# Decoder layer on eight cores: rebuilt order of the merge and the queries, one query quarter a step later, and the output weights' remainders on GpSimd

## The edit

Six edits, all of order or of placement:

- The last chunk of `merge` stands directly behind the first three, ahead of the first transposes, with ScalarE's and VectorE's orders to match; `q_half(0, 0)` comes after all four transposes.
- In the cross loop, the queries of blocks 4 to 7 are cut: two quarters, then the scores of step k + 5, then the third quarter, and the fourth in step k + 1. Their rounding and remainder move a step later.
- The last class of keys projects its keys before its values, and its values are transposed after the tile's probabilities.
- In steps with j == 2 the FFN tile's transpose and its remainder come before the context product and the inversion; block 6 is normalised at j == 2.
- The remainders of the output weights (`wo`) move from VectorE to GpSimd (`wo_rest`), and GpSimd's four additions of the cross-attention's bias stand at steps 6, 9, 13, 17 instead of 8 to 11.
- In the tail, ScalarE writes the rounded part of the adapter's activations with a second activation; VectorE's cast is gone, and `output(2)` comes before `split_a(1)`.

```diff
@@ -318,7 +318,10 @@
...
         QUERY_STEPS = {(n - 2) * GH - 1 if n > 3 else max(FIRST_QUERIES): n for n in range(3, NG)}
+        SPREAD_QUERIES = {k: n for k, n in QUERY_STEPS.items() if n > 3}
+        LATE_QUERIES = {k + 1: n for k, n in SPREAD_QUERIES.items()}
         OUT_STEPS = {(STRIDE + 1) * GH + 1 + i: i for i in range(QT)}
+        NORMALISE_STEPS = {n * GH + (2 if n == NG - 2 else GH - 1): n - 1 for n in range(1, NG)}
         FFN_LN_STEPS = {k + 5: FFN_LN + i for k, i in OUT_STEPS.items()}
...
@@ -345,7 +348,7 @@
...
-        XB_STEPS = {2 * GH + i: CROSS_LN + QT + i for i in range(QT)}
+        XB_STEPS = {k: CROSS_LN + QT + i for i, k in enumerate((6, 9, 13, 17))}
...
@@ -420,9 +423,13 @@
...
                 pe.wait_ge(cls_lo, QUARTERS * (r + 1))
-                class_project(r, 1, "cvT")
-                class_project(r, 0, "ck")
-                class_values(r)
+                if r == STRIDE - 1:
+                    class_project(r, 0, "ck")
+                    class_project(r, 1, "cvT")
+                else:
+                    class_project(r, 1, "cvT")
+                    class_project(r, 0, "ck")
+                    class_values(r)
...
@@ -644,14 +651,14 @@
...
             merge(2)
+            merge(3)
             pe.wait_ge(ident_in, 16)
             transpose_z(0)
-            merge(3)
             transpose_z(1)
             bias_row()
-            q_half(0, 0)
             transpose_z(2)
             transpose_z(3)
+            q_half(0, 0)
             bias_columns()
...
@@ -680,6 +687,8 @@
...
                 transpose_p(i)
+                if CLASS_STEPS.get(i) == STRIDE - 1:
+                    class_values(STRIDE - 1)
                 if i == TT - 2:
...
@@ -706,15 +715,17 @@
...
                     k = n * GH + j
-                    if k + AHEAD < NH:
+                    if k + AHEAD < NH and k not in SPREAD_QUERIES:
                         cross_scores(k + AHEAD, (0,))
                     scores_by_key(n, j)
-                    if k + AHEAD < NH:
+                    if k + AHEAD < NH and k not in SPREAD_QUERIES:
                         cross_scores(k + AHEAD, (1,))
...
                         sums(n - 1)
+                    if j == 2 and k in CROSS_LN_STEPS:
+                        transpose_z(CROSS_LN_STEPS[k])
                     if j == 2 and n >= 1:
...
@@ -723,9 +734,13 @@
...
                         queries(3, FIRST_QUERIES[k])
-                    elif k in QUERY_STEPS:
-                        queries(QUERY_STEPS[k])
-                    if k in CROSS_LN_STEPS:
+                    elif k in SPREAD_QUERIES:
+                        queries(SPREAD_QUERIES[k], range(0, 2))
+                        cross_scores(k + AHEAD)
+                        queries(SPREAD_QUERIES[k], range(2, KC - 1))
+                    elif k in LATE_QUERIES:
+                        queries(LATE_QUERIES[k], range(KC - 1, KC))
+                    if j != 2 and k in CROSS_LN_STEPS:
                         transpose_z(CROSS_LN_STEPS[k])
...
@@ -822,7 +837,7 @@
...
             for r in range(STRIDE):
-                units.filled(sp, "ck", r)
+                units.filled(sp, "ck" if r < STRIDE - 1 else "cvT", r)
                 if r + 1 < STRIDE:
...
@@ -904,6 +919,11 @@
...
+            def wo_rest(c):
+                pool.wait_ge(wo_hi, c + 1)
+                nc.gpsimd.tensor_tensor(wo[:, LO, c, :], wo_raw[:, LO, c, :], wo[:, HI, c, :].bitcast(FP32), ALU.subtract
+                                        ).then_inc(wo_lo, 1)
+
             def w1_rest(i, c):
...
@@ -961,6 +981,8 @@
...
                         add_bias(XB_STEPS[k])
+                    if k in WO_STEPS:
+                        wo_rest(WO_STEPS[k])
                     if k in W1_STEPS:
...
@@ -1027,17 +1049,27 @@
...
-            def class_all(r):
+            def class_vT(r):
                 src = units.filled(act, "cvT", r)[:, 0:KEYS]
...
                                      ).then_inc(units.s_free("cvT", r), 1)
+
+            def class_keys(r):
                 src = units.filled(act, "ck", r)[:, 0:KEYS]
...
                                      ).then_inc(units.s_hi("ck", r), 1)
+
+            def class_all(r):
+                if r == STRIDE - 1:
+                    class_keys(r)
+                    class_vT(r)
+                else:
+                    class_vT(r)
+                    class_keys(r)
...
@@ -1114,18 +1146,18 @@
...
             m_round(2)
+            m_round(3)
             ln_apply(0)
-            m_round(3)
+            merged(0)
             ln_apply(1)
+            merged(1)
+            ln_apply(2)
+            merged(2)
+            merged(3)
             z_hi(0)
-            merged(0)
-            merged(1)
-            merged(2)
             z_hi(1)
-            merged(3)
-            ln_apply(2)
+            ln_apply(3)
             nc.scalar.copy(bias_row_sb[0:2, :], units.filled(act, "bias_row")[0:2, :]).then_inc(units.s_free("bias_row"), 1)
-            ln_apply(3)
             z_hi(2)
...
@@ -1185,8 +1217,10 @@
...
                         ctx_hi(CONTEXT_STEPS[k])
-                    if k in QUERY_STEPS:
-                        cross_q(QUERY_STEPS[k])
+                    if k == max(FIRST_QUERIES):
+                        cross_q(3)
+                    elif k in LATE_QUERIES:
+                        cross_q(LATE_QUERIES[k])
                     if k in WO_STEPS:
...
@@ -1215,8 +1249,9 @@
...
             for blk in range(NBLK):
-                nc.scalar.activation(af[:, blk, :], units.filled(act, "a", blk), ACT.Relu, bias=ba_dn
-                                     ).then_inc(units.s_free("a", blk), 1)
+                src = units.filled(act, "a", blk)
+                nc.scalar.activation(a_hl[:, blk, :], src, ACT.Relu, bias=ba_dn).then_inc(a_hi, 1)
+                nc.scalar.activation(af[:, blk, :], src, ACT.Relu, bias=ba_dn).then_inc(units.s_free("a", blk), 1)
...
@@ -1252,11 +1287,6 @@
...
-            def rest_of_rows(rounded, raw, dst, c, done):
-                dve.wait_ge(rounded, c + 1)
-                nc.vector.tensor_tensor(dst[:, LO, c, :], raw[:, LO, c, :], dst[:, HI, c, :].bitcast(FP32), ALU.subtract
-                                        ).then_inc(done, 1)
-
             def m_rest(k):
...
@@ -1280,6 +1310,10 @@
...
                                                ALU.add, ALU.subtract).then_inc(units.s_free("ck", r), 1)
+                if r < STRIDE - 1:
+                    class_values(r)
+
+            def class_values(r):
                 src = units.filled(dve, "cv", r)[:, 0:KT * P].rearrange("p (c d) -> p c d", d=P)
...
@@ -1417,9 +1451,8 @@
...
             def split_a(blk):
+                dve.wait_ge(a_hi, blk + 1)
                 units.left(dve, "a", blk)
-                nc.vector.tensor_copy(a_hl[:, blk, :], af[:, blk, :]).then_inc(a_hi, 1)
-                dve.wait_ge(a_hi, blk + 1)
                 nc.vector.tensor_tensor(a_hl[R:P, blk, :], af[R:P, blk, :], a_hl[R:P, blk, :].bitcast(FP32),
...
@@ -1444,17 +1477,17 @@
...
             nc.vector.tensor_tensor(bq_hl[:, :, LO], bq, bq_hl[:, :, HI].bitcast(FP32), ALU.subtract).then_inc(bq_split, 1)
+            merged(0)
+            merged(1)
+            ln_stats(3)
+            merged(2)
+            merged(3)
             z_lo(0)
-            merged(0)
-            ln_stats(3)
-            merged(1)
-            merged(2)
             z_lo(1)
-            merged(3)
             ln_stats(4)
-            ln_stats(5)
             z_lo(2)
             z_lo(3)
+            ln_stats(5)
             nc.vector.tensor_reduce(key_bias[:, :], units.filled(dve, "key_bias")[:, 0:2 * KC].rearrange(
...
@@ -1528,24 +1563,30 @@
...
                     k = n * GH + j
-                    if k + AHEAD < NH:
+                    if k - 1 in LATE_QUERIES:
+                        maxima(k + AHEAD, (0,))
+                        cross_q(LATE_QUERIES[k - 1])
+                        maxima(k + AHEAD, (1,))
+                    elif k + AHEAD < NH and k not in SPREAD_QUERIES:
                         maxima(k + AHEAD, (0, 1) if k > 0 else (1,))
-                    if k - 1 in CROSS_LN_STEPS:
+                    if k - 1 in CROSS_LN_STEPS and j != 3:
                         z_lo(CROSS_LN_STEPS[k - 1])
-                    if k - 1 in QUERY_STEPS:
-                        cross_q(QUERY_STEPS[k - 1])
+                    if k in CROSS_LN_STEPS and j == 2:
+                        z_lo(CROSS_LN_STEPS[k])
+                    if k - 1 == max(FIRST_QUERIES):
+                        cross_q(3)
                     if j == 2 and n >= 1:
                         invert(n - 1)
-                    if j == 3 and n >= 1:
-                        normalise(n - 1)
+                    if k in NORMALISE_STEPS:
+                        normalise(NORMALISE_STEPS[k])
                     if k - 1 in OUT_STEPS:
...
                         ln_stats(FFN_LN_STEPS[k + 3])
-                    if k - 1 in WO_STEPS:
```

(5 more changed lines are left out.)

## The computation

```python
x = x + self_attention(layernorm(x))           # x (4, 1024, 512), causal, one head of 512
x = x + cross_attention(layernorm(x), ctx)     # 16 heads of 32; head h sees the keys s with (s - h) % 4 == 0
x = x + ffn(layernorm(x))
# ffn: base = z @ W_base + b_base
#      h = relu(z @ Wd1[e] + bd1[e]); recon = h @ Wd2[e] + bd2[e]       for 8 autoencoders e
#      idx = argmin_e mean((recon - z) ** 2)                            for each batch
#      out = base + relu(z @ Wa_down[idx] + ba_down[idx]) @ Wa_up[idx] + ba_up[idx]
```

## The kernel as it stood

| | |
|---|---|
| time, median of 3 runs | 370.3 us (370.09 to 392.57) |
| the profiled execution's own time | 370.13 us |
| its span on the slowest core (5) | 368.3 us |
| spans of the eight cores | 364.4 to 368.3 us |
| PE busy | 356.2 us, 97% |
| DVE busy | 258.8 us, 70% |
| ACT busy | 169.9 us, 46% |
| POOL busy | 133.6 us, 36% |

### Its profile

One profiled execution on the slowest core, in us unless ns is written; L12 is line 12 of the kernel. 1 busy time (PEld: TensorE's weight loads), 2 busy tenths in 40 slices (PEclk: granted clock), 3 DMA queues, 4 the chain that ended last, 5 costly groups with the idle time before them and its releaser, 6 DMA issues.

```text
span 368.3 us, 5331 instructions; the slowest of 8 cores (364.4 to 368.3 us)
## 1 busy us (share of the span) xinstructions
PE 356.2 (97%) x1926; PEld 283.4 (77%) x1926; DVE 258.8 (70%) x457; ACT 169.9 (46%) x317; POOL 133.6 (36%) x149
## 2 busy tenths in 40 slices
PE   8799999999999999999899999999999999999994
PEld 8588888988988887775665676458888888887983
DVE  1685755574584749888999478646799987768754
ACT  3588324353233611476556424727064754656410
POOL 4247641200010008255997746415715200000170
PEclk9999999999999999999999999999999999999999
DMA  7970031420504552044442331051200000000013
GB/s 194 319 218 0 4 142 44 124 62 2 184 3 130 162 144 65 14 100 120 121 115 61 99 104 31 1 174 57 71 0 0 3 0 3 0 0 0 6 40 116
DMA packets 12860, 27.91 MB, mean 76 GB/s; under 512 B 2273, under 2 KB 4450, under 8 KB 11682
## 3 DMA queue, kind: packets, MB, share of 16 engines
q1 hardware_dynamic: 12754, 27.17, 25.5%
q0 software_dynamic: 80, 0.39, 0.4%
HBM read 19.04 MB, written 2.10 MB: 57 GB/s over the span
## 4 chain that ended last, share of the span: by engine, by line
PE 76%; DVE 11%; DMA 5%; POOL 3%; issue 2%; SPq 1%; ACT 1%; POOLq 0%; DVEq 0%; ACTq 0%
PE psum L367 45%; PE psum L603 12%; PE psum L496 4%; DVE cmx L1338 4%; PE psum L527 3%; PE psum L546 3%; PE psum L568 2%; DMA f_v<-in_s_wqk 2%; PE psum L375 2%; PE psum L556 2%; POOL xs L891 2%; DMA wv<-p 1%; DMA f_expert<-in_expert_rows,row 1%; DVE zt L1257 1%; DVE stats L1235 1%
## 5 line engine op out<-in xcount | busy, mean ns | idle before, releaser
L1338 DVE TENSOR_REDUCE cmx<-psum 128x2 f32<-128x512 f32 x64 | 42.3, 681 | 11.8 <-PE psum L527 11.4
L1083 ACT ACTIVATE f_v<-psum 128x512 f32<-128x512 f32 x64 | 34.7, 596 | 22.9 <-PE psum L546 22.9
L1391 DVE SCALAR_TENSOR_TENSOR f_zt<-psum,smalls,f_v 128x512 f32<-128x512 f32 x64 | 43.3, 742 | 0.0
L864 POOL TENSOR_SCALAR rstd<-mv 128x1 f32<-128x1 f32 x24 | 5.9, 246 | 101.4 <-DVE mv L1237 100.8
L899 POOL TENSOR_TENSOR f_pt<-f_v 128x512 f32<-128x512 f32 x24 | 31.3, 1313 | 18.5 <-PE psum L556 10.1
L1108 ACT ACTIVATE f_zt<-f_zt 128x1024 f32<-128x1024 f32 x32 | 33.5, 1052 | 1.3 <-DVE f_zt L1391 1.3
L527 PEld LDWEIGHTS psum<-keys,wv 97*128 97x128 f32 x128 | 21.9, 189 | 15.4 <-issue 8.3
L1101 ACT ACTIVATE f_p<-psum,smalls 128x512 f32<-128x512 f32 x16 | 11.0, 688 | 49.1 <-PE psum L367 49.1
L367 PE MATMUL psum<-zt,q 128*128 128x256 f32 (+3 forms) x192 | 33.5, 329 | 0.0
L367 PEld LDWEIGHTS psum<-zt,q 128*128 128x128 f32 x192 | 29.4, 189 | 2.6
L527 PE MATMUL psum<-keys,wv 97*128 97x256 f32 x128 | 27.3, 299 | 2.5 <-DVE cmx L1338 1.4
(11 more groups left out here) (155 smaller groups left out, 707.5 us busy)
## 6 DMA issues: line engine op xcount, KB each, us to landing
f_cwq<-in_classes SPq DMA_DIRECT2D x4, 1024.0 KB, 7.1
xs<-in_x SPq DMA_DIRECT2D x8, 256.0 KB, 10.1
wv<-p SPq DMA_DIRECT2D x16, 128.0 KB, 2.5
wv<-inv SPq DMA_DIRECT2D x16, 128.0 KB, 2.5
f_v<-in_s_wqk SPq DMA_DIRECT2D x3, 512.0 KB, 8.3
f_wv<-in_s_wvT SPq DMA_DIRECT2D x1, 1024.0 KB, 13.2
cross_keys<-inv SPq DMA_DIRECT2D x4, 256.0 KB, 6.8
keys<-cross_keys SPq DMA_DIRECT2D x4, 256.0 KB, 3.4
```

The costliest lines, as they stand in the source:

```text
L1083: nc.scalar.activation(cpT[:, n % 2, j, c, :], stps[:, c, :], ACT.Exp, scale=cross_scale).then_inc(cp_done, 1)
L1338: nc.vector.tensor_reduce(cmx[:, k // 2 % 4, at:at + 2], sps[:, s, :].rearrange("p (a n) -> p a n", a=2), AX.X, ALU.max).then_inc(cmax_don ...
L1391: nc.vector.scalar_tensor_tensor(diff[:, u % 2, c, :], units.filled(dve, "rec", u, c), b2[:, e, c:c + 1], zf[:, blk, c, :], ALU.add, ALU.s ...
```

## Forecast, written ahead of the run

The prediction took TensorE to bound the kernel, with only its waits to win: 0.5 (start) + 1.3 (remainders) + 0.3 (transpose), about 2 us of 370.3. It forecast 368.4 us, range 366.6 to 370.8.

## On the chip

Run time went down by 0.56%.

The changed kernel takes 368.4 us (median of 5 runs, lowest 367.96), the kernel before 370.32 us (median of 5, lowest 370.09). The ratio is 0.9944, with a 95% interval of 0.9925 to 0.9963: 2 us faster, 0.56%. In some executions the cores of one die run at a lower granted clock and the time is some per cent longer; medians here are of all runs, ratios and their intervals leave those out. In a later set of runs, beside new runs of before, the ratio was 0.9940 (0.9911 to 0.997). The profiled execution took 367.96 us, with a span of 366.2 us on its slowest core (7); the other cores lie between 364.1 and 365.9 us.

A forecast was written before the change was run, and what follows sets the result against it.

The forecast's parts named there:

- the largest term of the sum: Cross loop: output weights' remainders leave VectorE for GpSimd, giving back 1.0 to 1.4 us, entered as 1.3 us.
- Nothing but TensorE's waits can be won: Whole kernel: TensorE is busy 356.2 of 368.3 us and no matmul is removed, so only its waits can be won back.
- The first stage gives 0.5 us: Start: TensorE's wait for the merge's last chunk, behind a normalisation on ScalarE, should vanish; the longer 1.5 us wait stays.
- The output weights' remainders on GpSimd give 1.0 to 1.4 us: Cross loop: about 6 us of remainders leave VectorE, which holds TensorE up for 1.4 us; 1.0 to 1.4 us returns.
- GpSimd's sums would stay in time: Cross loop: GpSimd takes the remainders in steps cleared of its bias additions, so its sums were expected without delay.
- The transpose ahead of the inversion gives a few tenths late in the loop: Late in the cross loop: moving the transpose ahead of the inversion gives a few tenths, entered as 0.3 us.
- The cut queries give zero: Cross loop: later stacking keeps or lengthens a 1.0 us wait, cutting relieves the steps around it; taken as zero.
- The price that the prediction named: Cross loop: the late query quarter delays stacking by 1 to 2 us; TensorE's 1.0 us wait remains or grows by up to 1 us.
- the slower case: Cross loop: later stacking stalls TensorE 1 us at each of four cut blocks against a 1 us gain: 373.5 us; no separate chance.
- The tail gives nothing: Tail: ScalarE's second activation, 0.69 us, replaces VectorE's 0.70 us cast ahead of the same subtraction, so nothing is gained.

## Looking back

### Why the prediction was right, and what in it was not

The forecast was 368.4 us with a range of 366.6 to 370.8. The measured time is the same 368.4 us, but the largest term of the sum did not come, and edits that had been taken at nothing or left out made up for most of it. The main cause of the outcome: no work left TensorE, which is busy for 97% of the span; four stretches lost some of its waits. With only the first stage's order changed the kernel ran at 0.9978 of before, with all but that at 0.9967; the product, 0.9945, is the whole change's 0.9944.

- **Nothing but TensorE's waits can be won.** Right. TensorE's busy time is 356.2 us before and 356.9 after on the slowest cores, and the stretch from the last block's sums to the loss takes 104.03 us in both.
- **The first stage gives 0.5 us**, the wait for the last chunk of the merged weights. About right in size: changed alone it gave 0.22% (0.07% to 0.37%), about 0.8 us, and the three last chunks then ran as one piece of 36 matmuls. Right in mechanism: the wait for the last chunk stood on seven of the eight cores before, 0.35 to 1.03 us, and on the average core it is 0.66 to 0.72 us in the three profiles with the old order and at most 0.09 us in four with the new one. A wait of some 0.36 us for a normalised tile came in place of one of 0.19 us, so about 0.5 us is what the profiles show; the rest of the 0.8 us lies within the interval.
- **The output weights' remainders on GpSimd give 1.0 to 1.4 us.** This step failed. Moved alone, together with the spread bias additions, they made the kernel slower: 370.84 us against 369.61, ratio 1.0034 (1.002 to 1.0048). The prediction had taken the 1.4 us from the profile of the slowest core, of which 0.9 us was a single wait that core 0 of the same execution did not have. An ordinary core waited 1.0 us for the maxima before and 0.9 us with the remainders moved: 0.1 us was won. The prediction had also said that GpSimd's sums would stay in time. They did not: TensorE waited 0.6 us for GpSimd's addition of probabilities with the move alone and 1.1 us on every core of the changed kernel, a wait that the kernel before did not have; four operations of 1.29 us each had been put into the stream that feeds those sums. GpSimd's bias additions moved with the remainders in every kernel, so what their new places do alone was not tried.
- **The transpose ahead of the inversion gives a few tenths late in the loop.** Right. Two waits of 0.25 and 0.33 us, on every core before and still there with the remainders moved alone, became one of 0.30 us. The loop of the kernel with this edit and whole queries takes 91.40 us, against 91.78 us for the same loop without it.
- **The cut queries give zero.** This step failed as well, in the kernel's favour. With the remainders on GpSimd, the cross-attention's loop took 91.40 us with whole queries, and 90.58, 90.74 and 90.98 us in three profiles with cut ones (medians of the cores). The waits for the maxima shrank from 0.9 us to 0.2 us on an ordinary core, and it was the cut that took them away, on top of the 0.1 us of the moved remainders. The price that the prediction named is there but small: in the three profiles with cut queries TensorE waits for stacked queries on four, five and eight of eight cores, 0.2 to 1.3 us each, against four cores and 0.2 to 1.0 us before. The waits lie at one of the four blocks, not at all four (one of 0.24 us apart), so the slower case did not come; its own terms, four waits of 1 us less a gain of 1 us, give 373.3 us, not the 373.5 stated.
- **Both edits of the loop together** gave little, 91.01 us before and 90.58 to 90.98 after, as neither pays without the other. The remainders moved alone cost 0.8 us of the loop. The cut queries with the remainders on VectorE took 91.67 us, with 2.8 us of waits for the maxima on an ordinary core, and 5 us more on two cores of eight. Those two cores show a danger that the move takes away and that was seen beside the cut queries only: with whole queries and the remainders on VectorE, no core of 16 in two profiles took more than 1.77 us. A subtraction of two SBUF operands, 0.68 us when undisturbed, took 7.83 us on VectorE while GpSimd ran six operations without a gap, and TensorE waited 5.80 us for the maxima behind it. The profile of before hinted at it: the same subtraction took 0.68 us once and 1.54 to 1.77 us three times on its slowest core. The prediction read these 1.7 us as VectorE's work, not as its wait for GpSimd. The Trainium skill, in "SBUF — State Buffer" under "SBUF: two separate sides", says that a VectorE operation with two SBUF inputs and a GpSimd operation that reads SBUF contend for a shared pair of ports: whichever starts first has it for its whole instruction, and the other waits. The trace agrees for the waits behind one operation (1.68 us), and goes further at 7.83 us: the waiting operation was passed over five times.
- **Missing from the sum: the last class of keys.** Its values projected second and transposed behind the probabilities took 0.4 us out of the self-attention (112.06 to 111.68 us), in a stretch that no other edit touches. All five profiled executions with this edit show 111.6 to 111.7 us, all three without it 112.06 or 112.07. The trace of before had the waits, 0.30 us for VectorE's values in one line.
- **The tail gives nothing.** It gave 0.3 us: from the adapter's first matmul to the last it is 9.0 to 9.1 us in the five executions with the edit and 9.32 to 9.35 in the three without. The second activation is not where VectorE's cast had been: it starts 0.58 us after the first, where the cast started 0.72 us after it, and `output(2)` no longer stands behind the second split. How the 0.3 us divides between the two was not tried.

The sum from what was measured is about 0.8 + 0.4 + 0.2 + 0.3 = 1.7 us (first stage, class, loop, tail), against a measured 2 us; some 0.3 us are not assigned and lie within the intervals. The forecast had 0.5 + 0 + 1.6 + 0 = 2.1 us, rounded to 2, which would be 368.3 us; it said 368.4. A right total here was partly luck.

### What to carry to other kernels

Before moving an operation from VectorE to GpSimd, look at what TensorE takes from GpSimd a step later and whether that stream has gaps: the subtraction that took VectorE 0.68 us took GpSimd 1.29 us. But first read whether VectorE's operation is long because it is work or because it stands behind GpSimd: the same form with two lengths in one trace (0.68 and 1.7 us) is the sign, and such a wait can grow to several microseconds on single cores. And where eight cores run the same program, price a wait from several of them: here the slowest core's 0.9 us wait was its own, while a wait of 0.3 us that every core had was gained in full. And try two edits of one loop apart and together: here either one without the other made the loop slower, and both made it a little faster.

### What the runs showed of the hardware that had not been expected

- One VectorE subtraction with two SBUF operands was held up over six GpSimd operations in a row, 7.83 us (7.76 on the other core) instead of 0.68, on two cores of eight; on the others it came through after one (1.68 us) or sooner (0.86 us). Where it came through after one, the GpSimd operation that followed took 1.73 us instead of 1.28.
- TensorE's granted clock fell in the first stage of the changed kernel's first profile, and the mean clocks of the three other runs of that set that count in the ratio are as low (0.988 to 0.996, against 0.994 to 1.0 in the later set's profile). Core 2, columns: stretch and its length, busy time of PE, PEld, DVE, ACT and POOL, granted clock, DMA share, GB/s:

```profile
8.00:12.00 4.00, 4.00 (x19) 3.24 (x18) 2.93 (x5) 1.88 (x4) 0.00 (x0) 1.00 0.82 249
12.00:16.00 4.00, 3.71 (x16) 2.74 (x15) 2.89 (x8) 1.86 (x3) 2.64 (x6) 0.93 1.01 295
16.00:20.00 4.00, 4.00 (x21) 3.41 (x20) 2.59 (x6) 3.13 (x6) 1.05 (x3) 0.81 1.05 352
...
28.00:32.00 4.00, 4.00 (x31) 3.83 (x31) 1.62 (x3) 3.72 (x7) 3.68 (x5) 0.92 0.00 0
32.00:36.00 4.00, 4.00 (x23) 3.40 (x22) 2.32 (x4) 3.67 (x7) 2.21 (x1) 1.00 0.00 0
```

  It shows 0.81 of the full level of 2.4 GHz from 16 to 28 us, with TensorE busy nearly throughout before it fell. Six of the eight cores (2 to 7) showed it, two of them (2 and 3) until 28 us, the others until some 23 us; TensorE was still busy without a gap when it rose again. Cores 0 and 1, which kept 1.00, had waited 1.9 and 1.0 us shortly before 16 us. Four profiles with the same program of the first stage, a later one of the changed kernel among them, show 1.00 there, and so does core 4 of the kernel before, which was busy without a gap from 8 to 28 us. So the program alone does not bring it on; what does was not found. What it cost: less the waits for the merge's chunks, the stretch from the first merge matmul to the first value product took 30.2 us on cores 2 and 3 and 29.2 to 29.7 us on cores 4 to 7, against an average of 29.2 us in the second profile of the same kernel; 29.6 against 29.2 over all cores.
